# Megakernel of attention, scan layers and experts on eight cores: last pair's chain split, mean corrected after the down product, skip term and filters reordered on PE

## The chip, the cores and the metric

One Trainium2 chip, all 8 cores, one launch. Each core works on its own 4 of the 32 columns of x; the cores share nothing but HBM and exchange nothing. The metric is the device time of the slowest core in microseconds, the median of several runs.

## The reference

`x` is 64 steps x 32 columns x 1024. Three blocks are added to it in turn, each on the layer norm of its input. Cut to what matters:

```
x = x + xattn(norm(x), ctx)                       # 16 heads, 257 keys a row of x
x = x + attn(norm(x)):
      h = gelu(norm(x) @ w_down.T + b_down)       # 1024 -> 128
      h2 = hydra(hydra(h))                        # two layers with the same weights
      up = (h + a*h + (1-a)*h2) @ w_up.T + b_up
      returns norm(x) + up
x = x + ffn(norm(x)):                             # 4 experts of rank 16, best 2 gated by softmax

hydra(u): z, xBC, dt = u @ in_w.T
      xBC = silu(causal_conv7(xBC)); xs, B, C = xBC
      y = forward scan + backward scan            # 64 steps, 4 heads, state 16
      y = y + xs * (xs @ fcD.T + D)               # the skip term, a factor for each head and token
      y = y * silu(z); y = y * rsqrt(mean(y*y) + 1e-5) * norm_w
      returns y @ out_w.T
```

## The kernel before, in words

**Stream.** A core handles its 64 steps as 32 pairs (`PAIRS`). For each pair, 1 MB of ctx goes through a ring of five slots of `K`; PE multiplies it by WKV (L988), ACT copies (L807), PE makes scores (L1010) and turns the keys (L1015), DVE takes the maximum (L470), ACT the exponential (L814), DVE normalises (L480) and PE turns the probabilities (L1023) and weights the keys (`weighted`, L1041) into `CTX_PS`. The 257th key is kept apart: POOL copies each pair's last probability into a column of `PL` (`keep_last`, L397). For every four pairs (`GROUP`) PE turns PL (`lasts_by_pair`, L1030), DVE spreads the rows of the group into `PD` (`spread_lasts`, L487), PE adds their products to `CTX_PS` (`weighted_lasts`, L1049), and DVE copies the group into `CTXH` in four pieces (`keep_ctx`, L499). Tokens lie in two tiles of 128; the first is taken through the value products and the norm inside the loop over pairs, the second, tile 1, only after the last pair.

**After the last pair.** PE's order is written out by hand (L1145 to L1190). POOL adds up the rows of the weights WA (`weight_sums`, L381, L385), and PE multiplies the sum by a constant matrix, so that `WMEAN_PS` holds the mean of each weight column (L1169). The value products (`values_up`, L1056) give the attention's output, which DVE adds to X (`add_up`, L507). For tile 1 no normalised rows are made: `centred` (L513) subtracts the mean of the weights from WA, giving WN, in two halves; PE turns X itself (L981) and multiplies it by WN (`down`, L1063), and ACT scales each row by RSTD as it copies the result (`copy_down`, L836). DVE makes the statistics (L430, L435). PE turns the rows back (`inputs`, L1082) for ACT's gelu (L873). The 68 columns of the experts (`NA`, the low part) follow in `LOW_PS`. RSTD comes from POOL (L352), which makes `TAPW`, filter weights times projection weights (L410), just ahead of it, once four loads of scan weights have landed.

**A layer** (`for y in range(LAYERS)`). PE: projections DT and X0 (L1217, L1218), seven shifted products as a filter for B and C (`BC_PS` in GEN_PS) and for two groups of X1 (L1195), the gates Z (L1233), products of B and C (L1205), rows by time (`by_time`, L1247), segment sums (L1256), results (`results`, L1270), output product and mean square (`out_project`, L1280, L1284). DVE: softplus mixed with the filter of X0 (L575 to L620), decays (L608), products with the reach (`GM`, L626), scaled products, both ways added, the skip factor and its diagonal DG, and `with_skip` (L653) which adds DG to GH; then W = exp(segments) * GH (L659) and the gate (L666). ACT: silu of each part, exponentials, squares, Ln and Exp for the rsqrt. In layer 0, PE also does `linear_up` (L1070) and `linear_bias` (L1076), and DVE `with_bias` (L530), which adds `b_up` to X. In layer 1 PE does `rows_before` (L1289).

**Waits.** Every handover is a semaphore (`wait_ge`, `then_inc`); each engine takes its instructions in the order in which they are written. PSUM is eight banks under several names: `O_PS[0]` is `CTX_PS`, `O_PS[1]` is `CT_PS[0]`, `Y_PS` are C_PS, S_PS and CT_PS[1]. Scan tensors lie in slots of K, so rows of the trace print them as K. An fp32 matmul leaves two records in the trace, so "x16" is eight products.

## Time and profile before

| what | us |
|---|---|
| median of 3 runs (290.31 to 292.65) | 292.04 |
| the profiled execution | 288.25 |
| its span, slowest core (cores 280.8 to 286.4) | 286.4 |
| last piece of ctx on the critical chain landed at | 215.1 |

| engine | busy share of the span |
|---|---|
| PE | 88% |
| PE weight load | 59% |
| DVE | 37% |
| ACT | 28% |
| POOL | 10% |

DMA is busy at nine tenths or more until about 215 us and nearly idle after 230. The times of single instructions are those of this one execution; to compare with the median of the runs, add the difference between 292.04 and 288.25.

### The profile page before, as it was taken

How to read it: one execution, taken by the hardware profiler on the slowest of the kernel's cores; microseconds unless marked ns; L12 is line 12 of the kernel's file. 1: busy time of each engine (PE TensorE's matmuls, PEld its weight loads, DVE VectorE, ACT ScalarE, POOL GpSimd, SP SyncE). 2: the span in 40 equal slices, each digit the busy share in tenths (PEclk: the TensorE clock that was granted, in tenths of full speed). 3: DMA queues.
4: the chain of work that ended last, by engine and by line, in shares of the span. 5: the costliest groups of instructions: out<-in, count | busy, mean ns of one | idle time of the engine just before them, and what ended most of it. 6: DMA issues, size and time to landing. Idle time of an engine off the chain costs nothing.

```text
span 286.4 us, 5302 instructions; the slowest of 8 cores (280.8 to 286.4 us)
## 1 busy us (share of the span) xinstructions
PE 251.9 (88%) x2117; PEld 169.2 (59%) x2117; DVE 106.5 (37%) x320; ACT 80.5 (28%) x215; POOL 29.2 (10%) x99
## 2 busy tenths in 40 slices
PE   0389999999898898898899979998899899898994
PEld 0368556555555555555566546665556699896751
DVE  0613112421243141133225331431323449778542
ACT  1104121221121211122121212222122067765352
POOL 7200000000000000000000013000000720000020
PEclk9999999999999999999999979999999799999798
DMA  7999999999999999999999999999999800000003
GB/s 137 322 340 334 303 354 333 347 343 338 343 327 339 346 342 343 333 343 322 352 338 346 340 323 312 340 355 332 335 336 282 214 21 2 0 3 0 0 2 146
DMA packets 12856, 75.66 MB, mean 264 GB/s; under 512 B 1696, under 2 KB 2080, under 8 KB 4896
## 3 DMA queue, kind: packets, MB, share of 16 engines
q1 hardware_dynamic: 12832, 75.32, 79.2%
q8 instruction: 17, 0.28, 0.5%
q14 instruction: 7, 0.06, 0.1%
HBM read 74.27 MB, written 1.05 MB: 263 GB/s over the span
## 4 chain that ended last, share of the span: by engine, by line
DMA 49%; PE 40%; DVE 5%; ACT 2%; POOL 2%; issue 2%; SPq 1%; DVEq 0%; ACTq 0%
DMA K<-ctx 46%; PE CT_PS L988 15%; DMA X<-x 3%; PE S_PS L1010 2%; PE S_PS L1195 2%; PE CT_PS L1092 2%; PE CTX_PS L1041 1%; PE GEN_PS L1195 1%; PE S_PS L1056 1%; DVE K L643 1%; PE C_PS L1015 1%; PE S_PS L1099 1%; PE S_PS L981 1%; POOL WSUM L381 1%; PE CT_PS L1063 1%
## 5 line engine op out<-in xcount | busy, mean ns | idle before, releaser
L988 PE MATMUL CT_PS<-K,WKV 128*64 128x256 f32 x1024 | 125.5, 387 | 14.0 <-DMA K<-ctx 13.0
L988 PEld LDWEIGHTS CT_PS<-K,WKV 128*64 128x64 f32 x1024 | 72.2, 138 | 49.2 <-ACT CT L807 11.0
L470 DVE TENSOR_REDUCE NEGMAX<-S_PS 128x1 f32<-128x257 f32 x32 | 13.5, 420 | 94.0 <-PE S_PS L1010 94.0
L814 ACT ACTIVATE PR<-S_PS,NEGMAX 128x257 f32<-128x257 f32 x32 | 15.3, 477 | 96.7 <-DVE NEGMAX L470 96.7
L807 ACT COPY CT<-CT_PS 128x256 f32<-128x256 f32 x32 | 11.9, 373 | 53.6 <-PE CT_PS L988 53.6
L397 POOL COPY PL<-PR 128x1 f32<-128x1 f32 x32 | 5.9, 184 | 181.6 <-DVE PR L480 181.6
L1010 PE MATMUL S_PS<-CT,QB 128*128 128x257 f32 x64 | 21.7, 421 | 0.1
L1010 PEld LDWEIGHTS S_PS<-CT,QB 128*128 128x128 f32 x64 | 9.6, 190 | 9.6 <-issue 9.2
L487 DVE TENSOR_TENSOR PD<-PT_PS,CONSTS 32x512 f32<-32x512 f32 x8 | 5.4, 679 | 26.0 <-PE PT_PS L1030 26.0
L1041 PE MATMUL CTX_PS<-PT,C 128*64 128x64 f32 x256 | 14.5, 234 | 0.0
L1023 PEld LDWEIGHTS PT_PS<-CONSTS,PR 128*128 128x128 f32 x64 | 6.5, 143 | 13.0 <-issue 9.2
L1023 PE MATMUL PT_PS<-CONSTS,PR 128*128 128x128 f32 x64 | 14.1, 302 | 0.0
L1041 PEld LDWEIGHTS CTX_PS<-PT,C 128*64 128x64 f32 x256 | 10.0, 136 | 5.3 <-issue 5.2
L473 DVE COPY C<-C_PS 128x256 f32<-128x256 f32 x32 | 13.2, 412 | 0.0
L820 ACT COPY PT<-PT_PS 128x256 f32<-128x256 f32 x32 | 11.9, 373 | 1.6 <-PE PT_PS L1023 1.1
L981 PE MATMUL S_PS<-CONSTS,XN 128*128 128x128 f32 x8 | 1.9, 424 | 11.8 <-DVE XN L444 11.8
L1015 PE MATMUL C_PS<-CONSTS,CT 128*128 128x128 f32 x64 | 12.2, 273 | 0.0
L480 DVE TENSOR_SCALAR PR<-PR,RSUM 128x257 f32<-128x257 f32 x32 | 11.4, 356 | 1.1
L1015 PEld LDWEIGHTS C_PS<-CONSTS,CT 128*128 128x128 f32 x64 | 9.0, 140 | 3.3
L499 DVE COPY CTXH<-CTX_PS 64x128 f32<-64x128 f32 x32 | 9.2, 288 | 3.0 <-PE CTX_PS L1049 2.7
L981 PEld LDWEIGHTS S_PS<-CONSTS,XN 128*128 128x128 f32 x8 | 1.6, 224 | 11.8 <-issue 11.8
L430 DVE BATCH_NORM_STATS2 STATS<-X 128x6 f32<-128x512 f32 x8 | 5.1, 683 | 8.2 <-DMA X<-x 8.2
...
## 6 DMA issues: line engine op xcount, KB each, us to landing
...
```

The lines of the kernel that those rows point to most:

```text
L470: V.reduce_max(NEGMAX[:, i % 2:i % 2 + 1], S_PS[i % 2][:, 0:NKV], AX.X, negate=True).then_inc(max_made, 1)
L473: V.tensor_copy(C[:, i % 3, :, :].rearrange("p a b -> p (a b)"), C_PS[:, 0:KMAIN]).then_inc(c_copied, 1)
L480: V.tensor_scalar(PR[:, i % 2, :], PR[:, i % 2, :], RSUM[:, one], None, ALU.mult).then_inc(probs_made, 1)
L499: last = V.tensor_copy(CTXH[odd * LKV:(odd + 1) * LKV, t, :, at:at + 2 * GROUP * NB].rearrange("p h (j a b) -> p h j a b", a=2, b=NB)[:, : ...
L807: A.copy(CT[:, i % 2, 0:KMAIN], CT_PS[i % 2][:, 0:KMAIN]).then_inc(ct_copied, 1)
L814: A.activation(PR[:, i % 2, :], S_PS[i % 2][:, 0:NKV], ACT.Exp, bias=NEGMAX[:, one], scale=1.0, accum_out=SUMS[:, one]).then_inc(exp_made, 1)
L820: A.copy(PT[:, i % 2, :, :].rearrange("p a b -> p (a b)"), PT_PS[:, 0:KMAIN]).then_inc(pt_copied, 1)
L988: last = mm(CT_PS[i % 2][c * LKV:(c + 1) * LKV, 0:KMAIN], WKV[:, e, :], K[:, i % SLOTS, e, c, :], start=e == 0, stop=e == EC - 1)
L1010: mm(S_PS[i % 2][:, 0:NKV], QB[:, i, :, :].rearrange("p a n -> p (a n)"), CT[:, i % 2, :], start=True, stop=True).then_inc(s_filled, 1)
L1015: last = tr(C_PS[:, c * P:(c + 1) * P], CT[:, i % 2, c * P:(c + 1) * P], IDENT)
L1023: last = tr(PT_PS[:, c * P:(c + 1) * P], PR[:, i % 2, c * P:(c + 1) * P], IDENT)
L1041: last = mm(CTX_PS[part, n * QW:(n + 1) * QW], C[:, i % 3, c, part], PT[:, i % 2, c, part], start=n == c == 0, stop=False, skip_group_chec ...
```

## The change

Five things are changed.

1. *Last pair.* The turning of PL is done twice in the last group: once for pairs 28 to 30 ahead of the last probabilities, into C_PS, once for pair 31, into S_PS[0]; POOL's last `keep_last` waits for the first. DVE spreads each part by itself (192 and 64 columns), and PE adds the large part before `weighted(31)`. The four copies into CTXH are shared, two on DVE, two on ACT. `WMEAN_PS` moves to C_PS and its product behind the value products; the gelu table is loaded earlier.
2. *Mean.* For tile 1, X is multiplied by WA as it is. ACT copies WMEAN to SBUF, and DVE subtracts WMEAN times 1024 times the row's mean from the result (`shifted_rows`), while the factor RSTD comes in as a diagonal matrix (`DIAG`) by which `inputs(1)` multiplies instead of the identity. The low part is corrected later (`shifted_low`). WN is now made for the 68 columns of the low part only, by one subtraction of 8 x 68 from SBUF.
3. *with_bias(0)* moves from behind the decays of layer 0 to ahead of the layers, and waits for the load of `b_up` alone, which now counts with `mid_w_loaded`.
4. *Layers, PE.* `gates` comes behind the filter of B and C, `products` ahead of the second group of X1. The skip term is added on PE: `skips` multiplies by DG into the bank into which `results` then adds W's product; `with_skip` is gone, and DVE's order is changed to suit. The mean squares get banks of their own (`MS_PS` = C_PS, S_PS[0]), and PE does both of them ahead of the second group's output product.
5. *Layers, ACT.* The silu table is loaded ahead of the wait, the gates' silu goes before those of X1, the copy of XT before the exponential, and the two Ln before the two Exp.

The core of the diff:

```diff
@@ POOL
+                if i == PAIRS - 1:
+                    pool.wait_ge(plt_filled, PAIRS // GROUP)
                 pool.tensor_copy(PL[:, i:i + 1], PR[:, i % 2, KMAIN:NKV]).then_inc(pl_kept, 1)
@@ DVE
-                for a in range(2):
+                for a in range(2) if i < PAIRS - 1 else range(1):
                     for odd in range(2):
+                        last = V.tensor_copy(*ctx_places(g, a, odd))
+            def centred():
+                dve.wait_ge(down_kept, 2)
+                V.tensor_tensor(WN[:, :, 0:NA], WA[:, :, DM:], WMEAN[:, DM:].unsqueeze(1).broadcast_to([P, EC, NA]), ALU.subtract).then_inc(wn_made, 1)
+            def row_scales():
+                dve.wait_ge(rstd_made, 2 * TILES)
+                V.tensor_scalar(DIAG[:, :], IDENT, RSTD[:, 1, 1:2], None, ALU.mult).then_inc(scales_made, 1)
+                dve.wait_ge(scales_made, 1)
+                V.tensor_scalar(SHIFTS[:, 1:2], SHIFTS[:, 0:1], RSTD[:, 1, 1:2], None, ALU.mult).then_inc(scales_made, 1)
+            def shifted_rows():
+                dve.wait_ge(down_filled, 2)
+                V.scalar_tensor_tensor(HR[:, 1, 0:DM], WMEAN[:, 0:DM], SHIFTS[:, 0:1], CT_PS[1][:, 0:DM], ALU.mult, ALU.add).then_inc(rows_made, 1)
...
             for half in range(2):
-                centred(half)
                 add_up(1, half, S_PS[half])
             stats(1, 1)
+            row_shifts()
+            centred()
+            row_scales()
+            shifted_rows()
+            with_bias(0)
...
-                if y == 0:
-                    with_bias(0)
                 reaching_products(y)
-                for g in range(GROUPS):
-                    scaled_products(y, g)
-                    both_ways(y, g)
-                    skip_factors(y, g)
-                    skip_diagonals(y, g)
-                    with_skip(y, g)
-                for g in range(GROUPS):
-                    kernel_of_steps(y, g)
+                scaled_products(y, 0)
+                both_ways(y, 0)
+                skip_factors(y, 0)
+                skip_diagonals(y, 0)
+                skip_factors(y, 1)
+                scaled_products(y, 1)
+                both_ways(y, 1)
+                kernel_of_steps(y, 0)
+                skip_diagonals(y, 1)
+                kernel_of_steps(y, 1)
@@ ACT
+            act.wait_ge(group_filled, PAIRS // GROUP)
+            for odd in range(2):
+                last = A.copy(*ctx_places(PAIRS // GROUP - 1, 1, odd))
+            last.then_inc(ctx_copied, 1)
+            A.preload_act_table_set("gelu_and_others")
+            copy_xt2(1, 0, PT_PS)
             copy_down(0, GEN_PS, NW)
-            A.preload_act_table_set("gelu_and_others")
-            copy_down(1, CT_PS[1], DM)
+            copy_xt2(1, 1, CTX_PS)
+            act.wait_ge(wmean_filled, 1)
+            A.copy(WMEAN, WMEAN_PS[:, 0:NW]).then_inc(down_kept, 1)
@@ PE
             def inputs(t, out):
-                pe.wait_ge(hr_made, t + 1)
-                tr(out[:, 0:P], HR[:, t, 0:DM], IDENT).then_inc(ht_filled, 1)
+                if t == 0:
+                    pe.wait_ge(down_kept, 1)
+                else:
+                    pe.wait_ge(scales_made, 2)
+                    pe.wait_ge(rows_made, 1)
+                mm(out[:, 0:P], HR[:, t, 0:DM], DIAG[:, :] if t else IDENT, start=True, stop=True).then_inc(ht_filled, 1)
...
-            pe.wait_ge(wn_made, 2)
+            inputs(0, H_PS[0])
             for half in range(2):
                 pe.wait_ge(xt2_copied, 3 + half)
                 down(1, CT_PS[1], half * EC // 2, (half + 1) * EC // 2, 0, DM, down_filled)
-            inputs(0, H_PS[0])
-            down(1, LOW_PS, 0, EC // 2, DM, NW, low_filled)
+            down(1, LOW_PS, 0, 3, DM, NW, low_filled)
             inputs(1, H_PS[1])
-            down(1, LOW_PS, EC // 2, EC, DM, NW, low_filled)
+            down(1, LOW_PS, 3, EC, DM, NW, low_filled)
...
                 filtered([BC_PS[g * L:g * L + NBC, 0:GT] for g in range(GROUPS)], P, NBC, y, range(GROUPS)).then_inc(bc_filled, 1)
+                gates(y)
                 for g in range(GROUPS):
+                    if g == 1:
+                        products(y)
                     filtered([X1_PS[g][:, 0:GT]], 0, P, y, [g], 0 if g else EARLY_TAPS[y]).then_inc(x1_filled[g], 1)
...
-                for g in range(GROUPS):
-                    results(y, g)
-                for g in range(GROUPS):
-                    out_project(y, g)
+                skips(y, 0)
+                results(y, 0)
+                skips(y, 1)
+                results(y, 1)
+                out_project(y, 0)
+                mean_squares(y, 0)
+                mean_squares(y, 1)
+                out_project(y, 1)
```

How the instructions stand, first on PE behind the last pair's scores, before the change (PL holds the last probabilities, PR the others, PD the spread rows, CTXH the attention's result, WVU the value weights):

```order
L1063 MATMUL GEN_PS<-WA,XNT 128x196 x3
L1023 MATMUL PT_PS<-CONSTS,PR 128x128 x2
L1063 MATMUL GEN_PS<-WA,XNT 128x196 x2
L1030 MATMUL PT_PS<-CONSTS,PL 32x128
L1041 MATMUL CTX_PS<-PT,C 64x64 x4
L1049 MATMUL CTX_PS<-PD,CLT 64x256 x2
L1063 MATMUL GEN_PS<-WA,XNT 128x196
L1169 MATMUL CT_PS0<-WSUM,EMEANS 128x196
L1056 MATMUL S_PS0<-WVU,CTXH 128x128 x4
L1056 MATMUL S_PS1<-WVU,CTXH 128x128 x4
```

and after it:

```order
L1121 MATMUL GEN_PS<-WA,XNT 128x196 x2
L1088 MATMUL C_PS<-CONSTS,PL 32x128
L1121 MATMUL GEN_PS<-WA,XNT 128x196 x2
L1073 MATMUL PT_PS<-CONSTS,PR 128x128 x2
L1088 MATMUL S_PS0<-CONSTS,PL 32x128
L1107 MATMUL CTX_PS<-PD,CLT 64x192 x2
L1099 MATMUL CTX_PS<-PT,C 64x64 x4
L1107 MATMUL CTX_PS<-PD,CLT 64x64 x2
L1121 MATMUL GEN_PS<-WA,XNT 128x196 x2
L1115 MATMUL S_PS0<-WVU,CTXH 128x128 x4
L1115 MATMUL S_PS1<-WVU,CTXH 128x128 x4
L1236 MATMUL C_PS<-WSUM,EMEANS 128x196
```

The turning of PL stands twice, once on each side of the last probabilities (PR), the large part of PD's product goes ahead of the one with PT, and the product with WSUM now follows the value products.

On DVE from the copies of CTXH to the first instruction of layer 0, before:

```order
L499 COPY CTXH<-CTX_PS 64x8x4x4 x4
L513 TENSOR_TENSOR WN<-WA,CT_PS0 128x4x196
L507 TENSOR_TENSOR X<-X,S_PS0 128x512
L513 TENSOR_TENSOR WN<-WA,CT_PS0 128x4x196
L507 TENSOR_TENSOR X<-X,S_PS1 128x512
L430 BN_STATS STATS<-X 128x6 x2
L435 BN_AGGR MV<-STATS 128x2
L575 TENSOR_TENSOR SP<-PT_PS,SMALLS 128x16
```

and after:

```order
L518 COPY CTXH<-CTX_PS 64x8x4x4 x2
L524 TENSOR_TENSOR X<-X,S_PS0 128x512
L524 TENSOR_TENSOR X<-X,S_PS1 128x512
L445 BN_STATS STATS<-X 128x6 x2
L450 BN_AGGR MV<-STATS 128x2
L534 TENSOR_SCALAR SHIFTS<-MV 128x1
L529 TENSOR_TENSOR WN<-WA,WSUM 128x8x68
L539 TENSOR_SCALAR DIAG<-CONSTS,RSTD 128x128
L541 TENSOR_SCALAR SHIFTS<-SHIFTS,RSTD 128x1
L546 SCALAR_TENSOR_TENSOR HR<-WSUM,SHIFTS,CT_PS1 128x128
L568 TENSOR_TENSOR X<-X,K 128x1024
```

The two subtractions of 4 x 196 are gone from between the additions to X; one of 8 x 68, DIAG, two shifts, the corrected rows and the bias addition (X<-X,K 128x1024) follow the statistics.

On DVE in layer 0 from behind the decays to W (GM, GH, DG and W are printed as K, GD is the skip factor), before:

```order
L530 TENSOR_TENSOR X<-X,K 128x1024
L626 TENSOR_TENSOR K<-CT_PS0,CONSTS 128x256
L643 TENSOR_TENSOR K<-DT,K 128x512
L647 TENSOR_TENSOR K<-K 128x256
L632 TENSOR_TENSOR GD<-CT_PS1,SMALLS 128x4
L637 TENSOR_TENSOR K<-GD,CONSTS 128x256
L653 TENSOR_TENSOR K<-K 128x256
L643 TENSOR_TENSOR K<-DT,K 128x512
L647 TENSOR_TENSOR K<-K 128x256
L632 TENSOR_TENSOR GD<-CT_PS0,SMALLS 128x4
L637 TENSOR_TENSOR K<-GD,CONSTS 128x256
L653 TENSOR_TENSOR K<-K 128x256
```

and after:

```order
L675 TENSOR_TENSOR K<-CT_PS0,CONSTS 128x256
L692 TENSOR_TENSOR K<-DT,K 128x512
L696 TENSOR_TENSOR K<-K 128x256
L681 TENSOR_TENSOR GD<-CT_PS1,SMALLS 128x4
L686 TENSOR_TENSOR K<-GD,CONSTS 128x256
L681 TENSOR_TENSOR GD<-CT_PS0,SMALLS 128x4
L692 TENSOR_TENSOR K<-DT,K 128x512
L696 TENSOR_TENSOR K<-K 128x256
L702 TENSOR_TENSOR K<-K 128x256
L686 TENSOR_TENSOR K<-GD,CONSTS 128x256
L702 TENSOR_TENSOR K<-K 128x256
```

The bias addition no longer precedes the first product; each group has one addition of 128x256 less, and both skip factors, which need by_time's banks (CT_PS), stand ahead of the second group's scaled products.

## Rows read from the trace of the kernel before

**Rows 1.** The cores: us from first to last instruction, mean granted clock of PE

```profile
core 6: 286.4 us, clock 0.978
```

**Rows 2.** DVE of core 6 in time: start, us, engine, line, operation, [idle before <-releaser]

```profile
221.67 0.36 DVE L480 TENSOR_SCALAR PR<-PR,RSUM 128x257 f32<-128x257 f32 x1
223.38 0.68 DVE L487 TENSOR_TENSOR PD<-PT_PS,CONSTS 32x512 f32<-32x512 f32 x1 [1.36 <-PE PT_PS L1030]
224.81 1.19 DVE L499 COPY CTXH<-CTX_PS 64x128 f32<-64x128 f32 x4 [0.75 <-PE CTX_PS L1049]
```

**Rows 3.** PE of core 6 in time, from the weight sums to the layers

```profile
225.89 0.83 PE L1169 MATMUL CT_PS<-WSUM,EMEANS 128*128 128x196 f32 x2 [0.59 <-POOL WSUM L385]
226.51 3.39 PE L1056 MATMUL S_PS<-WVU,CTXH 128*128 128x128 f32 x16
...
235.21 0.34 PE L1217 MATMUL PT_PS<-INW,U 128*128 128x8 f32 x2
```

**Rows 4.** PE of core 0 in time, the same place and the end of layer 1

```profile
223.87 0.60 PE L1169 MATMUL CT_PS<-WSUM,EMEANS 128*128 128x196 f32 x2 [0.59 <-POOL WSUM L385]
...
231.30 1.01 PE L1063 MATMUL CTX_PS<-WN,XNT 128*128 128x68 f32 x8
232.14 0.34 PE L1217 MATMUL PT_PS<-INW,U 128*128 128x8 f32 x2
...
262.15 0.27 PE L1270 MATMUL C_PS<-K 64*64 64x64 f32 x2 [1.26 <-DVE K L659]
...
267.20 0.63 PE L1322 MATMUL S_PS<-LIN,HF 128*128 128x69 f32 x4
```

**Rows 5.** Stretches of core 6: busy us of each engine, PEclk, DMA share, GB/s

```profile
224.00:226.70 2.70, 1.99 (x9) 1.31 (x10) 1.22 (x5) 0.00 (x0) 1.68 (x3) 0.89 0.90 227
226.70:230.00 3.30, 3.30 (x20) 3.30 (x19) 2.51 (x4) 0.00 (x0) 2.80 (x1) 0.57 0.55 194
263.00:265.20 2.20, 0.96 (x3) 0.13 (x1) 2.10 (x7) 0.76 (x2) 0.00 (x0) 1.00 0.00 0
267.00:268.00 1.00, 1.00 (x7) 1.00 (x6) 0.74 (x4) 0.23 (x2) 0.00 (x0) 0.54 0.00 0
```

**Rows 6.** POOL of core 0 in time

```profile
226.18 2.81 POOL L410 TENSOR_TENSOR TAPW<-TAPB,INW 128x1232 f32<-128x1232 f32 x1 [2.36 <-DMA OWT<-owt]
...
229.36 0.55 POOL L352 TENSOR_TENSOR RSTD<-VE,MHALF 128x1 f32<-128x1 f32 x1
```

**Rows 7.** POOL of core 6 in time

```profile
227.11 2.80 POOL L410 TENSOR_TENSOR TAPW<-TAPB,INW 128x1232 f32<-128x1232 f32 x1 [1.28 <-DMA OWT<-owt]
```

**Rows 8.** Core 4 in time, PE and POOL

```profile
222.78 0.60 PE L1169 MATMUL CT_PS<-WSUM,EMEANS 128*128 128x196 f32 x2 [0.60 <-POOL WSUM L385]
...
223.71 2.82 POOL L410 TENSOR_TENSOR TAPW<-TAPB,INW 128x1232 f32<-128x1232 f32 x1 [0.97 <-DMA OWT<-owt]
```

**Rows 9.** PE of core 6 in time, layers 0 and 1

```profile
237.84 3.38 PE L1195 MATMUL S_PS<-U,TAPW 128*128 128x128 f32 x28
...
247.84 0.27 PE L1270 MATMUL C_PS<-K 64*64 64x64 f32 x2 [0.38 <-DVE K L659]
...
248.41 0.22 PE L1270 MATMUL CT_PS<-K 64*64 64x64 f32 x2
...
265.23 0.27 PE L1270 MATMUL C_PS<-K 64*64 64x64 f32 x2 [1.26 <-DVE K L659]
...
271.62 0.56 PE L1322 MATMUL S_PS<-LIN,HF 128*128 128x69 f32 x4
```

**Rows 10.** DVE of core 6 in time, layers 0 and 1

```profile
241.34 1.22 DVE L530 TENSOR_TENSOR X<-X,K 128x1024 f32<-128x1024 f32 x1
242.79 0.43 DVE L626 TENSOR_TENSOR K<-CT_PS,CONSTS 128x256 f32<-128x256 f32 x1 [0.23 <-PE CT_PS L1205]
...
260.18 0.42 DVE L626 TENSOR_TENSOR K<-CT_PS,CONSTS 128x256 f32<-128x256 f32 x1 [0.92 <-PE CT_PS L1205]
```

**Rows 11.** ACT of core 6 in time, the silu behind the last filter of layer 1

```profile
258.65 0.37 ACT L897 ACTIVATE K<-S_PS,SMALLS 128x128 f32<-128x128 f32 x1 [0.63 <-PE S_PS L1195]
```

More of the change, by code:

```diff
@@ L719, in _ @@
                     with_bias(1)
+                    shifted_low()
             def mix(t):
@@ L925, in _ @@
                     act.wait_ge(ms_filled[g], y + 1)
-                    A.activation(RS[:, g, :], O_PS[g][:, GT:2 * GT], ACT.Ln, bias=EPSC[:, :]).then_inc(ms_ln[g], 1)
+                    A.activation(RS[:, g, :], MS_PS[g][:, 0:GT], ACT.Ln, bias=EPSC[:, :]).then_inc(ms_ln[g], 1)
+                for g in range(GROUPS):
                     act.wait_ge(ms_ln[g], y + 1)
@@ L1257, in segments, with by_head @@
                 last.then_inc(seg_filled[g], 1)
[L1259 to L1264 removed]
+            def by_head(y, g, kernel, first, last_one):
                 for k in range(FT):
```

183 lines of the change are left out of this document (105 added, 78 removed).

## Prediction

> **What bounds the kernel now.** Read first the cores: the slowest is core 6, 286.4 us [rows 1]. The execution took 288.25 us, 1.85 more than that span, and the median of the runs shown is 292.04; I sum against the execution and move the median by the same amount. The page puts the first three quarters on the stream of ctx, which the change leaves as it is. What can move is the tail behind it, about 70 us, in which PE, DVE and ACT hand work to each other. I read it engine by engine in order of time, then the clock by stretch.
>
> In the last pair's chain DVE has the probabilities at 221.67 + 0.36 = 222.03, but starts PD only at 223.38, and the copies to CTXH end at 226.00 [rows 2]. PE waits 0.59 for the weight sums, does WMEAN at 225.89 and starts the value products (L1056) at 226.51; the layers' first product (L1217) comes at 235.21 [rows 3]. On core 0 L1169 stands at 223.87 and L1217 at 232.14: 8.27 us at full clock [rows 4]. On core 6 it takes 9.32, since the granted clock is 0.57 from 226.7 to 230 [rows 3, 5]. POOL builds TAPW beside this: it waits for a load until 227.11 on core 6, 226.18 on core 0, and needs 2.8 us; only behind it comes RSTD, done at 229.91 on core 0 [rows 6, 7]. In the layers PE waits for DVE ahead of the results (L1270): 0.38 us in layer 0, 1.26 in layer 1 [rows 9].
>
> **The last pair's chain.** The transposition for pairs 28 to 30 goes ahead of the last probabilities; only pair 31's follows. DVE starts the first PD at 222.05; 384 of 512 columns of a 0.68 us instruction [rows 2] are about 0.5: 222.6. PL's copy and the second transposition end by then too, the small PD by 222.95. PE does the large part of the last rows, weighted(31), and the small part, some 0.9 us of work: the group is filled at about 223.65. Four copies took 1.19 [rows 2]; two on DVE beside two on ACT take 0.6 to 0.75: 224.4. Weight matmuls cover PE's wait. WMEAN stands behind the value products now, and its sums were there by 225.89 [rows 3], before those end at 226.15. So the value products start at 224.4 instead of 226.51: **-2.1**. If ACT's copies cost double, -1.6.
>
> **From the value products to the layers.** Two WN instructions leave the path, and the down product waits for XNT alone. A PE record with a full load of 128 columns comes each 0.107 to 0.115 us (28 of L1195 in 3.2, eight of the low part in 0.84 [rows 4, 9]); one of 196 columns each 0.16. PE's work to L1217 is then 16 value records 1.75, WMEAN 0.35, eight transposing records 0.9, weight matmuls 0.65, the down product 1.75, the low part 1.7, the inputs 0.2: 7.3, with small waits 7.45. From 224.4: 231.85 at full clock.
>
> But a new wait is laid in. The second input is multiplied by DIAG, which needs RSTD, which stands behind TAPW in POOL's queue; before, RSTD came in time. From TAPW's start to RSTD is 3.73 us [rows 6]. Behind it DVE makes DIAG, a shift and the shifted rows: no row shows these, but a 257-column tensor_scalar is 0.36 [rows 2], so three small ones take 0.45 to 1.05 in a row; I take 0.7. Then PE does the input and five of eight low chunks, 5/4 of 0.84 [rows 4]: 1.2 with the handover. So L1217 cannot start before TAPW's start + 5.65 (5.4 to 6.0). Behind the waiting DIAG stand the bias addition and softplus on DVE, behind the waiting input the five chunks on PE.
>
> Core 6: 227.11 + 5.65 = 232.75. If its slow stretch comes again, PE loses some 1.7 us in it, since PE is full there now: 233.55. I take that: **-1.65** (at full clock -2.45). A full-clock core gains 8.27 - 5.65 = 2.62 less TAPW's lag behind L1169; over the eight cores the lag runs from 0.93 (core 4) to 2.31 (core 0) [rows 4, 6, 8], so the gain from 1.7 to 0.3, and six of the eight lie near 1.1, gain 1.5.
>
> The Trainium skill (GPSIMD Engine Reference, Key points) says that GpSimd shares its SBUF interfaces with VectorE and contends when VectorE reads two SBUF inputs. The new WN subtraction reads WA and WMEAN from SBUF and runs beside TAPW, where the old ones read PSUM; TAPW is 2.80 to 2.82 in the rows, beside instructions with one SBUF input or none [rows 6 to 8], so they do not decide it.
>
> **Layer 0.** DVE loses with_bias, 1.22 us (moved ahead, beside PE's five chunks, done before softplus can start), and with_skip twice, each the 256 columns of L626's 0.43; it is free at 241.34 instead of 242.56 [rows 10]. The B-C products now precede the last filter (1.6 us, half of L1195's records [rows 9]), so GM can start at 241.4 instead of 242.79 [rows 10], in the old frame. But by_time now waits for the silu of the last filter, 0.37 on ACT [rows 11] and two handovers, 0.5 in all, PE empty. Here DVE's gain of some 0.8 at W buys nothing, since linear_up fills PE up to the results: it ended at 247.84 - 0.38 = 247.46 and now ends at 247.96. Each skip group has 16 records like the results, whose 32 came between 247.84 and 248.45, 16 in 0.3 with their drain; I take 0.25 [rows 9]. So the results' end, and with it the output product and layer 1, moves by 0.12 + 0.25: **+0.35**. If the skip products did not overlap like the results, up to 0.5 each: +0.6.
>
> **Layer 1.** Nothing but rows_before fills PE here. DVE was free at 259.26 and waited 0.92 for GM [rows 10]. Now GM starts at once, DVE then waits for XT (the last filter's silu) till about 261.25 and ends W of group 0 at 263.55, of group 1 at 264.4, against 265.2. PE had done rows_before at 265.23 - 1.26 = 263.97; with 0.5 for the silu that is 264.45, and skips and results go without a wait. 0.8 earlier, less the skip group: **-0.55**. Behind it the mean squares of both groups go ahead of the second output product: 0.45 leaves one chain and 0.3 (an Exp more ahead) comes in, -0.15 more where the clock is full. In core 6's slow stretch from 267 (0.54 [rows 5]) PE is the bound and it is nothing.
>
> The silu table load, issued earlier, hides beside the B-C filter and lets the products come in time. The copies of WMEAN and HR on ACT and shifted_low on DVE lie beside PE's work. BUP is waited for only at about 232 and was issued before the stream's end; were it late, softplus would be.
>
> **Sum.** Core 6: -1.65 + 0.35 - 0.55 = -1.85. A usual full-clock core: -1.5 + 0.35 - 0.7 = -1.85; core 0 only -0.65. I take -1.9: 286.35 for the profiled execution, 290.1 for the median.
>
> **Rivals.**
> Clock regained. Before the late slow stretch PE did only 0.96 of 2.2 us of work, within it the wait of 1.26 [rows 5, 9], which the change removes. Core 0, not slowed, needs 5.05 us from L1270 to L1322 [rows 4], core 6 6.39 [rows 9]: 1.35 more, -3.25, 288.8. For it: most of what preceded the fall is gone. Against: a wait of 0.5 comes into each layer.
>
> TAPW slowed by the port. The subtraction's 0.7 us is the most that two inputs on DVE can add to TAPW, and through it to L1217: -1.2, 290.8. For it only the overlap, against it that TAPW is steady. That is the rule above at full price.
>
> The new wait costs the clock, and the kernel is slower. Place: PE after three low chunks, idle till DIAG, some 2 us on a core like core 0 (PE alone would be at L1217 at about 229.8, the bound is 226.18 + 5.65 = 231.83), 1 us on others. If the clock falls behind it, filters and products that bind layer 0 run slow: 0.43 of 3.3 us lost by rows 5 is 1.4, up to 1.7; I take 1.55. On a core like core 0: -0.65 + 1.55 = +0.9, 292.9. It decides from a lag of about 2 us, where the head gains under 0.6, and if such a core is the slowest; with a usual lag -0.3 remains. For it: PE was 1.99 of 2.7 us busy ahead of the fall at 226.7 [rows 5]. Against: the waits of 1.26 in layer 1 were on core 0 too, and it kept its clock there.
>
> The Trainium skill (TensorE: Matmul & The Clock Gate, What's actually happening) says that the throttled state is the default and activity releases it: this speaks for the first rival and the third at once, and against neither.
>
> **How the numbers follow.** The sum as worked: 0.50, its own range 289.0 to 291.2. Clock regained 0.27. New wait costs the clock, with a usual lag (-0.3) 0.11, slower 0.06. Port 0.06. About 1%, 2.9 us, is what a measurement of this kernel tells from no change. Faster by over 1%: the 0.27 and the edge of the first case, 0.29. Slower by over 1% needs three times the slow case's 0.9: 0.04. The rest, 0.67, is within. The range reaches to the clock rival and the lesser slow cases: 288.2 to 292.0.
>
> **What would show it.** Right: value products 2.4 us after the last probabilities instead of 4.5; PE empty ahead of the second input, DVE behind RSTD, L1217's successor 5.65 us after TAPW's start; linear_up up to the results in layer 0; no wait before the results of layer 1, and 0.5 before by_time in both. Wrong: no wait for DIAG (the head gains 2.4), TAPW above 3 us, filters at half clock in layer 0, no slow stretch late on any core, skip groups over 0.4 us, or one of the copies of CTXH on ACT over 0.5.

## The result

The changed kernel takes 289.45 us in the median of 20 runs, the kernel before 290.38 in 20 runs beside them. The ratio of the two is 1.0086 (95% interval 1.006 to 1.0112): slower by about 2.5 us. (The ratio leaves out executions that a lower clock on one half of the chip, a die, made over 1% longer; the two plain medians hold such executions, and that is why they stand the other way round.) The two profiled executions, 288.25 and 289.98, are 1.7 apart. In two later sessions the same kernel gave 1.0081 (1.0054 to 1.0109) and 1.0069 (1.003 to 1.0108).

The predicted time of 290.1 lies 0.65 above the median of 289.45 and inside its range, but that is luck. The base of 292.04 was a median of three runs and lay 1.7 us above that of twenty, and the plain medians moved by -0.9 where -1.9 was forecast. The change itself, by the ratio, was forecast at -1.9 us and came out at +2.5.

The profiled execution took 289.98 us. Lines have shifted: the value products are L1115 now, the first projection (L1217 before) L1280, the filter (L1195) L1258, the results L1332, POOL's TAPW L425 and RSTD L365. The cores:

```profile
core 2: 288.0 us, clock 0.972
...
core 4: 281.9 us, clock 0.998
...
core 6: 287.6 us, clock 0.889
```

Core 2 is the slowest. Cores 6 and 7 ended late because they came late out of the stream, most of which they ran at a granted clock of 0.81; they had their last probabilities at 226.3 and 225.3 us, the others at 219.3 to 221.8. Behind the stream they are the two fastest. So I compare what comes behind the last probabilities (the end of DVE's last normalisation, L495).

PE of core 2, from the value products to the results of layer 0, in order of time, as in [rows 3, 4]:

```profile
224.51 2.04 PE L1115 MATMUL S_PS<-WVU,CTXH 128*128 128x128 f32 x16
...
228.72 1.95 PE L1121 MATMUL CT_PS<-WA,XNT 128*128 128x128 f32 x16
230.51 0.78 PE L1121 MATMUL CTX_PS<-WA,XNT 128*128 128x68 f32 x6
233.34 0.46 PE L1144 MATMUL S_PS<-DIAG,HR 128*128 128x128 f32 x2 [2.05 <-DVE HR L546]
...
235.04 0.53 PE L1280 MATMUL PT_PS<-INW,U 128*128 128x8 f32 x2
...
236.99 3.09 PE L1258 MATMUL GEN_PS<-U,TAPW 128*48 128x128 f32 x28
...
246.19 1.14 PE L1313 MATMUL CT_PS<-TURN,K 128*128 128x132 f32 x8 [0.55 <-ACT K L947]
...
250.72 0.27 PE L1332 MATMUL C_PS<-K 64*64 64x64 f32 x2
```

The values start 2.7 us behind the last probabilities (221.8), near the 2.4 that was forecast. The low part's first three chunks end at 231.3, and then PE is empty for 2.05 us: the second input (L1144) waits for the corrected rows. What follows is slow: the filter of B and C takes 3.09 us. On core 4 it takes 1.67. The stretches of core 2 (busy us of PE, PEld, DVE, ACT, POOL; PEclk; DMA share; GB/s), to be read beside [rows 5]:

```profile
231.00:233.30 2.30, 0.29 (x3) 0.15 (x2) 1.59 (x5) 0.00 (x0) 1.98 (x5) 1.00 0.02 7
233.30:237.00 3.70, 3.66 (x22) 3.46 (x22) 1.46 (x4) 1.68 (x3) 0.00 (x0) 0.64 0.00 0
237.00:240.10 3.10, 3.10 (x30) 2.77 (x29) 3.00 (x13) 1.89 (x4) 0.00 (x0) 0.50 0.00 0
267.50:269.00 1.50, 1.30 (x65) 1.02 (x64) 0.90 (x4) 0.08 (x1) 0.00 (x0) 1.00 0.04 11
```

PE does 0.29 of 2.3 us of work, and behind that its clock is granted at 0.64 and then 0.50, the lower of the two levels (1.2 of 2.4 GHz). The last stretch is layer 1 at the results: the clock is whole. POOL and DVE of core 2, where PE is empty, as in [rows 6, 7]:

```profile
228.44 2.79 POOL L425 TENSOR_TENSOR TAPW<-TAPB,INW 128x1232 f32<-128x1232 f32 x1 [2.83 <-DMA OWT<-owt]
231.19 0.68 POOL L370 TENSOR_TENSOR VE<-MV,EPSC 128x1 f32<-128x1 f32 x1
231.95 0.55 POOL L365 TENSOR_TENSOR RSTD<-VE,MHALF 128x1 f32<-128x1 f32 x1
```

```profile
228.75 0.15 DVE L534 TENSOR_SCALAR SHIFTS<-MV 128x1 f32<-128x1 f32 x1
229.30 2.52 DVE L529 TENSOR_TENSOR WN<-WA,WSUM 128x544 f32<-128x544 f32 x1 [0.39 <-ACT WSUM L916]
232.53 0.29 DVE L539 TENSOR_SCALAR DIAG<-CONSTS,RSTD 128x128 f32<-128x128 f32 x1 [0.71 <-POOL RSTD L365]
232.74 0.21 DVE L541 TENSOR_SCALAR SHIFTS<-SHIFTS,RSTD 128x1 f32<-128x1 f32 x1
232.86 0.34 DVE L546 SCALAR_TENSOR_TENSOR HR<-WSUM,SHIFTS,CT_PS 128x128 f32<-128x128 f32 x1
```

TAPW starts when OWT has landed and takes its 2.8 us. The subtraction for WN, which takes 0.73 us when nothing disturbs it (experiments below), takes 2.52 and ends at 231.82, 0.59 behind TAPW's end. VE, which was to come at once behind TAPW, takes 0.68 and ends as WN does. So RSTD ends 4.06 us behind TAPW's start, not 3.73, and DIAG, the shift and the rows follow only then.

The four phases of each core, from the starts of such rows. Head: end of the last probabilities to the first projection. Layer 0: to the first projection of layer 1. Layer 1: to MID's first product (L1322 before, L1402 now). Tail: to ACT's last instruction.

| kernel, cores | wait ahead of input 2 | head | layer 0 | layer 1 | tail | sum |
|---|---|---|---|---|---|---|
| before, cores 0, 1, 4, 5 | 0 | 12.13 | 17.39 | 17.67 | 12.22 | 59.4 |
| before, cores 2, 6 | 0 | 13.18 | 17.39 | 19.03 | 12.15 | 61.7 |
| before, cores 3, 7 | 0 | 12.13 | 17.39 | 19.2 | 12.22 | 60.9 |
| after, cores 6, 7 | 0 | 10.78 | 17.80 | 16.90 | 12.15 | 57.6 |
| after, core 4 | 0.71 | 11.58 | 17.79 | 16.90 | 12.15 | 58.4 |
| after, core 3 | 1.19 | 12.34 | 17.80 | 16.90 | 12.15 | 59.2 |
| after, core 0 | 1.57 | 12.77 | 19.37 | 16.90 | 12.15 | 61.2 |
| after, core 5 | 2.05 | 12.92 | 19.40 | 16.90 | 12.15 | 61.4 |
| after, core 1 | 2.37 | 13.97 | 20.25 | 16.90 | 12.15 | 63.3 |
| after, core 2 | 2.05 | 13.24 | 20.67 | 16.90 | 12.15 | 63.0 |

This table is the result in small. Where PE does not wait, the change is worth 1.8 us against an undisturbed core of before and 4.1 against its slowest. Where it waits 1.57 us or longer, the wait and the slow stretch behind it take that back, 1.8 to 3.9 us more than an undisturbed core of before, and the time of the kernel is that of its slowest core. Core 2 of after against core 6 of before: the head is 13.24 against 13.18, layer 0 is 20.67 against 17.39, layer 1 is 16.90 against 19.03. What the change gives in layer 1 is spent in layer 0, and nothing comes in from the head.

In the layers there is no wait ahead of the results on any core (1.26 in layer 1 before [rows 9]), and a wait of 0.55 ahead of by_time (L1313) in both, as forecast:

```profile
263.98 1.14 PE L1313 MATMUL CT_PS<-TURN,K 128*128 128x132 f32 x8 [0.55 <-ACT K L947]
...
267.64 0.27 PE L1332 MATMUL C_PS<-K 64*64 64x64 f32 x2
```

### The profile page after: what moved, and what is told of

The parts are those of the page before. It is cut to its first block, busy times and chain, and to the rows that moved or that the text cites. A ratio compares the mean times of both kernels' runs of the same rounds, so it can differ in the third digit from the quotient of the medians.

```text
span 288.0 us, 5442 instructions; the slowest of 8 cores (281.9 to 288.0 us)
## 1 busy us (share of the span) xinstructions
PE 253.2 (88%) x2188; PEld 170.7 (59%) x2188; DVE 106.5 (37%) x319; ACT 80.7 (28%) x217; POOL 29.8 (10%) x99
## 4 chain that ended last, share of the span: by engine, by line
PE 49%; DMA 36%; SPq 8%; POOL 2%; DVE 2%; ACT 2%; issue 1%; ACTq 0%; DVEq 0%
DMA K<-ctx 27%; PE CT_PS L1038 20%; DMA OWT<-owt 7%; PE S_PS L1060 3%; PE S_PS L1258 2%; DMA X<-x 2%; PE CT_PS L1154 2%; SPq L340 2%; PE CTX_PS L1099 2%; PE GEN_PS L1258 2%; SPq L321 1%; PE PT_PS L1073 1%; PE C_PS L1065 1%; POOL TAPW L425 1%; SPq L334 1%
## 5 line engine op out<-in xcount | busy, mean ns | idle before, releaser
L501 DVE TENSOR_TENSOR PD<-PT_PS,CONSTS 32x512 f32<-32x512 f32 x7 | 4.7, 678 | 24.0 <-PE PT_PS L1080 24.0
L1065 PE MATMUL C_PS<-CONSTS,CT 128*128 128x128 f32 x64 | 12.5, 277 | 0.0
L495 DVE TENSOR_SCALAR PR<-PR,RSUM 128x257 f32<-128x257 f32 x32 | 11.4, 356 | 1.1
L518 DVE COPY CTXH<-CTX_PS 64x128 f32<-64x128 f32 x30 | 8.6, 288 | 3.1 <-PE CTX_PS L1107 2.8
L493 DVE RECIPROCAL RSUM<-SUMS 128x1 f32<-128x1 f32 x32 | 5.2, 164 | 7.7 <-ACT PR L858 7.5
```

Source lines behind the costliest of these rows:

```text
L495: V.tensor_scalar(PR[:, i % 2, :], PR[:, i % 2, :], RSUM[:, one], None, ALU.mult).then_inc(probs_made, 1)
L1065: last = tr(C_PS[:, c * P:(c + 1) * P], CT[:, i % 2, c * P:(c + 1) * P], IDENT)
```

## The experiments

Each diff is against the changed kernel unless it says otherwise. Ratios are to the kernel before on the same chip, with 95% intervals; e1 to e4, e5 to e8 and e9 to e12 share a chip each, and the changed kernel itself was not run beside e5 to e8. Waits and layer times are of one profiled execution each.

| run | ratio | interval | wait ahead of input 2, by core | layer 0 |
|---|---|---|---|---|
| e1 changed kernel again | 1.0081 | 1.0054, 1.0109 | 0.67, 0 x5, 2.14, 3.00 | 17.80 x6, 20.17, 21.12 |
| e2 busy gap | 0.9994 | 0.9971, 1.0016 | 0.85 at most | 17.80 x8 |
| e3 WN late | 1.0008 | 0.9975, 1.004 | 0 to 1.94 | 17.8 x6, 19.41, 20.50 |
| e4 scale first | 1.0105 | 1.0075, 1.0135 | 1.98 x7, 0 | 17.79 x2, 19.4 to 21.0 x6 |
| e5 taps behind the rows | 0.9924 | 0.9892, 0.9957 | 0 x8 | 18.17 x8 |
| e6 e5 and segments first | 0.987 | 0.9802, 0.9938 | 0 x8 | 17.52 x8 |
| e7 mean undone | 1.0032 | 0.9982, 1.0082 | 0.28 at most | 17.79 x8 |
| e8 e7, taps behind rstd | 0.9986 | 0.9942, 1.003 | 0.28 at most | 18.60 x7, 20.16 |
| e9 WN from PSUM | 1.0003 | 0.9944, 1.0062 | 0 to 2.33 | 17.80 x6, 19.77, 20.97 |
| e10 scan weights early | 0.9926 | 0.987, 0.9982 | 0.41 at most | 17.80 x8 |
| e11 e10 and segments first | 0.9842 | 0.9742, 0.9941 | 0 x8 | 17.14 x8 |
| e12 changed kernel again | 1.0069 | 1.003, 1.0108 | 0.52, 1.95, 0 x6 | 17.80 x7, 19.40 |

**e1 and e12: the changed kernel again,** unaltered, beside the others.

> The changed kernel unaltered, for the spread of its eight cores. Theory A (the new wait for DIAG behind TAPW sets the head, and the slow clock stretch that follows it in layer 0 eats the gain): the second input waits 0.7 to 2.4 us on every core whose PE ran the stream at full clock, and layer 0 takes 17.8 us from its first to layer 1's first projection where no slow stretch falls, 19.4 to 20.7 where one does; cores with the longer waits are the slowed ones. Layer 1 to MID 16.9 on all cores. Rival B (the slow stretch in layer 0 was an accident of one execution): 17.8 on nearly all cores whatever the wait.

> The changed kernel itself, unaltered, on the same chip and in the same rounds as e9 to e11. Expected: ratio to the kernel before 1.005 (1.000 to 1.011), the second input waiting 1.2 to 3 us on two or more cores and those cores slow in layer 0. If it comes out below 1.000 here, the sign of the change depends on the chip.

Both came out slower than before, with the same pattern: the cores that wait long are those slow in layer 0. The wait that e1 expected on every core was missing on five of eight, and e12 had one core with a long wait, core 1, where two or more were expected: OWT landed early enough on the others. Which cores have the long wait changes from run to run, with the landing of OWT. The sign is the same on the two chips of these runs.

**e2: is it the gap that costs the clock?**

```diff
+            keep_busy(S_PS[1], 8)
             inputs(1, H_PS[1])
```

> Eight products of the identity (2.0 us of PE work at full clock) into an idle PSUM bank stand ahead of the second input, so that PE works where it waited; nothing else changes and the output is the same. Theory A: the head does not get shorter (0 to +1.3 us on cores whose wait was under 2 us), but layer 0 takes 17.8 us on all or all but one core, where one to four cores took 19.4 to 20.7; time 1 us or more under the changed kernel. Rival C (what the clock follows is the filters or the layers' own waits, not this gap): slow stretches in layer 0 stay on some three or four cores, and the time is that of the changed kernel or 0.5 to 1 us above.

Eight products that nobody reads fill 2.0 us of PE ahead of the second input. PE of core 1:

```profile
232.42 2.00 PE L1026 MATMUL S_PS<-CONSTS 128*128 128x128 f32 x16
235.15 0.46 PE L1144 MATMUL S_PS<-DIAG,HR 128*128 128x128 f32 x2 [0.72 <-DVE HR L546]
...
237.55 1.67 PE L1259 MATMUL GEN_PS<-U,TAPW 128*48 128x128 f32 x28
```

The filter is back to 1.67 us and layer 0 to 17.80 on all eight cores. This gave back 0.9%, although the head is now 12.5 to 13.6 us on every core, where a core without a wait had 10.8. So it is the gap that costs the clock, and that is a loss of its own beside the wait.

**e3 and e9: why RSTD is 4.06 us behind TAPW's start.** In e3, `centred` comes behind the corrected rows.

```diff
             row_shifts()
-            centred()
             row_scales()
             shifted_rows()
+            centred()
```

> The subtraction that makes WN (two SBUF inputs) goes behind the shifted rows instead of ahead of DIAG, so it no longer runs beside TAPW. Theory D (DVE's two-input instruction and POOL's TAPW shut each other out: the subtraction took 1.2 to 2.5 us instead of 0.6 and the small VE on POOL behind it 0.68 instead of 0.19): TAPW start to RSTD falls from 4.05 to 3.6 us, VE back to 0.19, the subtraction to 0.6, the wait ahead of the second input 0.45 to 0.5 us shorter on every core. Rival E (VE is slow because the statistics come late or because POOL is slow behind TAPW): VE stays at 0.68, the wait stays. Total: -0.5 us, within what the runs can tell only just.

In e9 it stays in its place, and only the mean is read from PSUM:

```diff
-   ... WA[:, :, DM:], WMEAN[:, DM:].unsqueeze(1) ...
+   ... WA[:, :, DM:], WMEAN_PS[:, DM:NW].unsqueeze(1) ...
```

> The changed kernel with one operand moved: the DVE subtraction that makes WN reads the mean from its PSUM bank and not from the copy in SBUF; same place in DVE's order, same wait. Theory D (it is the two SBUF inputs that shut the subtraction out while GpSimd's tap product runs): WN takes 0.6 to 0.8 us on every core also where it starts inside the tap product, VE 0.19 us, TAPW's start to rstd 3.57 us instead of 4.05, waits ahead of the second input shorter by 0.4 to 0.5 us for the same taps; the rest of the wait stays, so the time is within 1 us of the changed kernel's. Rival: the subtraction is stretched again (over 1.2 us where it starts inside the tap product) and VE takes 0.6 us or more: then it is not the place of the operand.

POOL and DVE of core 2 of e9:

```profile
226.78 2.80 POOL L425 TENSOR_TENSOR TAPW<-TAPB,INW 128x1232 f32<-128x1232 f32 x1 [3.10 <-DMA OWT<-owt]
229.54 0.19 POOL L370 TENSOR_TENSOR VE<-MV,EPSC 128x1 f32<-128x1 f32 x1
```

```profile
227.39 0.72 DVE L529 TENSOR_TENSOR WN<-WA,C_PS 128x544 f32<-128x544 f32 x1 [0.40 <-ACT WSUM L916]
230.39 0.29 DVE L539 TENSOR_SCALAR DIAG<-CONSTS,RSTD 128x128 f32<-128x128 f32 x1 [2.28 <-POOL RSTD L365]
```

WN starts 0.61 us into TAPW here too, and takes 0.72: with one SBUF input less it isn't held up, and VE is 0.19. On the cores where OWT landed late, seven in each run, TAPW's start to RSTD's end is 3.56 to 3.59 (on the eighth it is 4.06 without any clash, since there TAPW starts early and RSTD waits for the statistics). So the second SBUF input costs 0.47 us of wait. The Trainium skill (SBUF — State Buffer, SBUF: two separate sides) says that DVE and GpSimd share one pair of SBUF ports under an exclusive lock, taken by a DVE instruction with two SBUF inputs against a GpSimd instruction that reads SBUF, and that whoever comes second stands still for the other's whole instruction. By that rule, the traces agree: WN stood behind TAPW, then VE behind WN. Both runs stay level with before, since the larger part of the wait, TAPW's late start, is still there. But beside the changed kernel on the same chips (1.0081 and 1.0069) both are some 0.7% lower, 2 us, where e3's expectation had 0.5. The 0.47 us alone does not account for that. That shorter waits also keep the clock on more cores is likely but not shown, as one profiled execution of each run has two fallen cores in e3 and e9 and two and one in e1 and e12; and the intervals of e9 and e12 overlap.

**e4 and e5: RSTD ahead of TAPW.** In e4 POOL's TAPW goes behind RSTD at once, with PE's wait for it moved to the first filter and `with_bias(0)` to behind W of layer 0.

```diff
+            rstd(1, 1)
             pool.wait_ge(scan_w_loaded, 64)
             pool.tensor_tensor(TAPW...).then_inc(taps_and_shift, 1)
-            rstd(1, 1)
             shifts(1)
```

> POOL makes RSTD ahead of TAPW; with_bias(0) goes behind W of layer 0 (where DVE waits for the results) so that it does not meet TAPW; PE waits for TAPW ahead of the first filter, not ahead of the first projection. Theory A: the wait ahead of the second input falls to 0.3 us or less, the first projection comes about 10.0 us after the last probabilities (11.6 to 14.0 with the change, 12.1 before), the filter then waits 0.3 to 1.5 us for TAPW, layer 0 at full clock on most cores, and the time is 1.5 to 3 us under the changed kernel. Rival F (PE merely waits at the filter for TAPW what it saved at the input, and the clock falls there): first projection at 10.0 but layer 0 longer by as much, slow stretches as before, time within 0.5 us of the changed kernel.

A miss, and the most instructive one. Core 0 of e4, POOL and DVE:

```profile
230.06 0.55 POOL L365 TENSOR_TENSOR RSTD<-VE,MHALF 128x1 f32<-128x1 f32 x1
230.58 3.09 POOL L426 TENSOR_TENSOR TAPW<-TAPB,INW 128x1232 f32<-128x1232 f32 x1
```

```profile
230.30 0.73 DVE L529 TENSOR_TENSOR WN<-WA,WSUM 128x544 f32<-128x544 f32 x1 [0.40 <-ACT WSUM L917]
230.94 2.81 DVE L539 TENSOR_SCALAR DIAG<-CONSTS,RSTD 128x128 f32<-128x128 f32 x1
233.67 0.20 DVE L541 TENSOR_SCALAR SHIFTS<-SHIFTS,RSTD 128x1 f32<-128x1 f32 x1
233.80 0.33 DVE L546 SCALAR_TENSOR_TENSOR HR<-WSUM,SHIFTS,CT_PS 128x128 f32<-128x128 f32 x1
```

DIAG, a 128x128 tensor_scalar with one SBUF tensor as input, 0.28 us elsewhere, takes 2.81 and ends with TAPW. TAPW for its part took 3.09, not 2.8, as WN had started 0.28 us ahead of it. So RSTD was early and DIAG late: the wait of 1.98 was made anew, on seven cores. On core 4 OWT landed a microsecond later, DIAG was through before TAPW began, and there was no wait. The same section of the Trainium skill counts DVE's two-port modes among what takes the lock; whether DIAG runs in one no run here shows directly. In e5, POOL waits for the corrected rows as well, and the rest is as in e4:

```diff
+            rstd(1, 1)
+            shifts(1)
+            pool.wait_ge(rows_made, 1)
             pool.wait_ge(scan_w_loaded, 64)
```

> The changed kernel with GpSimd's tap product moved behind rstd, the shifts and the correction of the second tile's rows (it waits for those rows), with_bias(0) moved to after kernel_of_steps(0, 1) and PE's wait for the taps moved to the first B-C filter. Theory E (what costs in the head is that the tap product stands in a row with the DVE instructions and with rstd: whichever of the two engines comes second waits for the whole of the other's instruction): no DIAG and no WN stretched, DIAG 0.28 and WN 0.73 us; the wait ahead of the second input at most 0.3 us on all cores, proj0-PR 10.8 to 11.1, proj1-proj0 17.8 and MID-proj1 16.9 on all cores; time 288.1 us (12.5 to 10.8 us of the head against the busy-gap run of 289.8). Rival F (the two-input instruction is slow for a reason of its own, as DMA arrival): DIAG or WN stretched again and a wait of 1 to 2 us, time 290 us or more. Rival G (the tap product, now late, holds the first B-C filter): a wait ahead of L1289's filters of over 0.3 us and proj0-to-proj1 above 18.2 us.

No wait ahead of the second input on any core, a head of 10.8 us on five, up to 11.66 on the others (core 5 waited 0.82 us for WA's load before the values), and 0.76% faster than before. Rival G had a part: the first filter waits 0.31 us for TAPW, 0.37 in layer 0:

```profile
230.38 0.46 PE L1146 MATMUL S_PS<-DIAG,HR 128*128 128x128 f32 x2
...
233.16 1.67 PE L1259 MATMUL GEN_PS<-U,TAPW 128*48 128x128 f32 x28 [0.31 <-POOL TAPW L428]
```

**e10: the cause at its root.** TAPW waits for four loads. They stood behind 0.5 MB of WUPN in SP's queue. Moved ahead of it, and ahead of SP's wait for a free slot:

```diff
+            sp.dma_start(CONSTS[:, P:], d["consts"]).then_inc(scan_w_loaded, 16)
+            sp.dma_start(INW[:, :], d["inw"]).then_inc(scan_w_loaded, 16)
+            sp.dma_start(TAPB...).then_inc(scan_w_loaded, 16)
+            sp.dma_start(OWT[:, :, :], d["owt"]).then_inc(scan_w_loaded, 16)
             sp.wait_ge(ct_filled, PAIRS - SLOTS + 1)
             sp.dma_start(WUPN[:, :, :], d["wupn"]).then_inc(mid_w_loaded, 16)
             sp.dma_start(BUPC[:, :], d["bupc"]).then_inc(mid_w_loaded, 16)
-            sp.dma_start(CONSTS[:, P:], d["consts"]).then_inc(scan_w_loaded, 16)
-            sp.dma_start(INW[:, :], d["inw"]).then_inc(scan_w_loaded, 16)
-            sp.dma_start(TAPB...).then_inc(scan_w_loaded, 16)
-            sp.dma_start(OWT[:, :, :], d["owt"]).then_inc(scan_w_loaded, 16)
```

> The changed kernel with the four transfers of the scan's weights (consts, inw, taps, owt) issued ahead of those of wupn and bupc and ahead of SP's wait for a free slot of K; nothing else. Theory B (the wait is owed to the tap product's start, and that to the DMA of its weights): TAPW starts within 0.3 us of the end of the weight sums on all cores (3.8 us behind the last probabilities), is over before MV is made, DIAG and WN and VE keep their short times, no wait ahead of the second input of over 0.3 us, proj0-PR 10.8, proj1-proj0 17.8 and MID-proj1 16.9 on all cores; ratio to the kernel before 0.991. Rival: what is moved ahead delays the last pairs' contexts by 0.5 us or more or the wait only moves to another transfer: time within 0.5 us of the changed kernel's.

Nearly as expected: TAPW starts on five cores at the end of the weight sums, on cores 0, 4 and 7 it still waits 0.7 to 1.2 us for OWT, which leaves PE a wait of 0.41 on core 4. Core 2:

```profile
222.23 1.69 POOL L398 TENSOR_TENSOR WSUM<-WSUM 128x392 f32<-128x392 f32 x2
223.88 2.81 POOL L425 TENSOR_TENSOR TAPW<-TAPB,INW 128x1232 f32<-128x1232 f32 x1
227.12 0.19 POOL L370 TENSOR_TENSOR VE<-MV,EPSC 128x1 f32<-128x1 f32 x1 [0.43 <-DVE MV L450]
```

```profile
229.53 0.46 PE L1144 MATMUL S_PS<-DIAG,HR 128*128 128x128 f32 x2
...
231.93 1.67 PE L1258 MATMUL GEN_PS<-U,TAPW 128*48 128x128 f32 x28
...
239.16 1.14 PE L1313 MATMUL CT_PS<-TURN,K 128*128 128x132 f32 x8 [0.55 <-ACT K L947]
```

No other edit than an earlier place for four loads, and the sign turns: 0.9926 (e12, the changed kernel beside it, 1.0069). How much is owed to the order of the loads and how much to their being issued before SP's wait was not run apart. On cores 3, 5 and 6 the values still start 3.0 to 3.8 us behind the last probabilities, a second late load. Core 5:

```profile
218.74 0.93 PE L1121 MATMUL GEN_PS<-WA,XNT 128*128 128x196 f32 x4 [1.01 <-DMA WA<-wa]
```

In the one trace of the kernel before no core waits for it.

**e6 and e11: the wait of 0.55 in the layers.** The segment products of one group go ahead of by_time, in both layers, upon e5 and upon e10. (e6's expectation puts the wait down to the decays; the rows name L947, the silu of the last filter.)

```diff
+                segments(y, 0)
                 by_time(y)
-                for g in range(GROUPS):
-                    segments(y, g)
+                segments(y, 1)
```

> The kernel of e5 and beside it segments(y, 0) ahead of by_time(y) in both layers, so that the 0.55 us that PE waits for ScalarE's decays ahead of by_time is filled by the two segment products. Theory: the wait of 0.55 us goes in both layers, proj1-proj0 17.8 -> 17.2 to 17.5 and MID-proj1 16.9 -> 16.3 to 16.6, time 0.5 to 1.1 us under e5. Rival: by_time's products are late by what is put ahead of them and the gates wait for them: proj1-proj0 and MID-proj1 within 0.1 us of e5's, time the same as e5's.

> The kernel of e10 with segments(y, 0) ahead of by_time(y) in both layers, as in e6. Expected: 0.6 to 0.65 us less in each layer (proj1-proj0 17.1 to 17.2, MID-proj1 16.25), ratio to the kernel before 0.986 to 0.988, 1.3 us under e10. Rival: in this kernel by_time's products are what the gates wait for, as they aren't late for the taps any more: under 0.3 us a layer.

Layer 0 loses 0.65 us and layer 1 0.65 (16.90 to 16.25) in both pairs. In e11 no row of by_time carries a wait:

```profile
239.90 1.06 PE L1313 MATMUL CT_PS<-TURN,K 128*128 128x132 f32 x8
...
241.70 1.97 PE L1128 MATMUL PT_PS<-WN,K 128*128 128x69 f32 x16
```

e11 is the fastest of all, 0.9842: head 10.78, layers 17.14 and 16.25, tail 12.14, 56.3 in sum, within 0.2 us on all cores, where e6 has 56.7. Its interval (0.9742 to 0.9941) is wide and overlaps those of e5, e6 and e10, so the order among these four is that of their phases more than of their times.

**e7 and e8: the mean part undone.** WN is again all 196 columns, subtracted from the PSUM bank, ACT scales the copy, `inputs` turns it back; WMEAN is again ahead of the values. e8 has TAPW behind RSTD too.

```diff
-                mm(out[:, 0:P], HR[:, t, 0:DM], DIAG[:, :] if t else IDENT, ...)
+                tr(out[:, 0:P], HR[:, t, 0:DM], IDENT).then_inc(ht_filled, 1)
...
+            pe.wait_ge(wsum_step, WSUM_STEPS)
+            mm(WMEAN_PS[:, 0:NW], EMEANS[:, :], WSUM[:, 0, :], ...)
             pe.wait_ge(ctx_copied, PAIRS // GROUP + 1)
             values_up(...)
```

> The changed kernel with its mean part undone: WN again 672 columns made by two DVE halves from PSUM, the second tile's product of WN, rstd applied by ScalarE's copy, no DIAG and no corrected rows; the chain of the last pair and the layers stay as changed. Theory H (the tap product ahead of rstd is the wait, with either form of the mean): the values still start 2.7 us after the last probabilities, the second input waits 1 to 2.5 us on the cores whose taps come late, TAPW's start to rstd 3.6 us as nothing on DVE has two SBUF inputs there, slow clock in layer 0 on those cores; time 290.0 us (289 to 291). Rival I (the mean part is what takes back the chain's gain): no wait of over 0.5 us, proj1-proj0 17.8 on all cores, time 288.3 us.

> The kernel of e7 with the tap product behind rstd and the shifts, and PE's wait for the taps at the first B-C filter. Theory H: no wait on rstd of over 0.5 us on any core, proj0-PR 10.9 to 11.6 (ScalarE's scaled copy of 0.3 to 0.4 us stands in the chain where DIAG's 0.28 us stood), proj1-proj0 17.8 and MID-proj1 16.9 on all cores, time 288.4 us, within 0.6 us of e5. Rival: the mean form of the change is worth 1 us or more by itself, time 289.5 us or more.

Both expectations missed. The values start 4.29 us behind the last probabilities, not 2.7, just where they started before. PE and POOL of core 0 of e7:

```profile
224.04 0.60 PE L1229 MATMUL C_PS<-WSUM,EMEANS 128*128 128x196 f32 x2 [0.97 <-POOL WSUM L398]
224.48 1.95 PE L1114 MATMUL S_PS<-WVU,CTXH 128*128 128x128 f32 x16
```

```profile
222.30 1.69 POOL L398 TENSOR_TENSOR WSUM<-WSUM 128x392 f32<-128x392 f32 x2
224.42 2.81 POOL L425 TENSOR_TENSOR TAPW<-TAPB,INW 128x1232 f32<-128x1232 f32 x1 [0.43 <-DMA OWT<-owt]
229.25 1.06 POOL L370 TENSOR_TENSOR VE<-MV,EPSC 128x1 f32<-128x1 f32 x1 [2.02 <-DVE MV L450]
230.40 0.55 POOL L365 TENSOR_TENSOR RSTD<-VE,MHALF 128x1 f32<-128x1 f32 x1
```

and DVE of the same core:

```profile
229.09 1.18 DVE L570 TENSOR_TENSOR X<-X,K 128x1024 f32<-128x1024 f32 x1
```

WMEAN waits 0.97 us for the weight sums, and the values stand behind it. So the split of the last pair's chain is worth nothing by itself: PE waited for the weight sums before as well (0.59 us at L1169 [rows 3, 4]), and with the split it only waits longer for them. It is the new place of WMEAN, behind the values, that lets the split count; e7 undoes it as a piece of the mean part. As a measure of the mean part's own cost the two runs don't serve, since I left `with_bias(0)` right behind the statistics: it has two SBUF inputs, DVE took it first (229.09 to 230.27), and VE stood 1.06 us till it was over. So either engine can be the one that waits. They show one thing more: with the mean made as before, layer 1 is 16.90 on all eight cores of both, so the mean part is not what removed the late slow stretch. What is left is the layers' part, which took out the wait of 1.26; no run undoes that part alone.

## Why the prediction was wrong

- **Last pair's chain: -2.1, measured -1.6.** The values came at 2.72 us behind the last probabilities, not 2.4; they had been at 4.3 (4.48 on core 6 alone). The term was mis-sized at one place: the second PD waits for the turning of PL, which stands behind two other transposing products on PE. The copies on DVE and ACT took 0.58, near the 0.6 counted. DVE of core 1 of the changed kernel:

```profile
220.23 0.28 DVE L501 TENSOR_TENSOR PD<-S_PS,CONSTS 32x128 f32<-32x128 f32 x1 [0.45 <-PE S_PS L1088]
```

- **The head's work: too small by 0.6.** 7.45 us from the values to the first projection was the estimate, 8.06 is what it takes without a wait (10.78 less 2.72). In e10 it is in two terms: 2.0 us of turned X and weight products between WMEAN and the down product, where 1.55 was counted, and 1.88 for the values instead of 1.75. So the most that the head could gain against a full-clock core was 1.35, before any wait.
- **The new wait: right in place, too small in size.** TAPW's start + 5.65 was the bound; without the lock it is 5.80 (e9, core 0), with it 6.26. The lock's 0.46 is the port rival's mechanism, which I had rated at 0.06 and put at the wrong instruction: TAPW keeps its 2.8 us where it starts first, WN stands behind it and VE behind WN. (Where WN had started first, TAPW was the longer one: 3.09 in e4, 3.21 on core 7 of e1.) I read from TAPW's steady 2.8 us that nothing would happen, when it is the one that comes second that stands still.
- **The step that failed** is the weighing in "A full-clock core gains ... six of the eight lie near 1.1, gain 1.5". With it fell the term of -1.65 for the head, which came out at +0.1 on the slowest core, and with it fell the clock behind the wait, which the sum put at nothing and which cost that core 2.9 us in layer 0 (20.67, where a core that kept its clock took 17.80). TAPW started 4.8 to 6.2 us behind the last probabilities before, and 3.8 to 7.0 after. A head without a wait needs it by 4.5 (10.78 less 6.26). By the rows of before every core was over that, by 0.3 to 1.6, and two of them, cores 0 and 7, by 1.6 (the prediction names core 0 alone; core 7's lag behind L1169 is 2.23); in the run after, five were over it by 1.6 or more. I took the usual core for a quantity that counts on the slowest: the core whose load is late is late by that itself, and the maximum over eight finds it. The case "slower, if such a core is the slowest", rated at 0.06, is the one that came.
- **The clock: two rivals came true at once.** "Clock regained" held for layer 1 on all cores of all thirteen profiled executions with the change's layers (19.03 and 19.2 to 16.90, and 16.25 in e6 and e11). "The new wait costs the clock" held in layer 0: 1.6 to 3.3 us on the cores with the long wait that fell, where I had 1.55, and on some up to 0.7 us more ahead of it (core 1 above: 7.00 us from TAPW's start to the first projection, not 6.26). I had given each a case of its own, as if one excluded the other, while the places are 30 us apart. With the change's head, 17 of the 18 profiled cores that waited 1.30 us or longer fell, and none that waited 1.19 or less. But core 7 of e4 waited 1.98 and kept its clock, and a core of e8 fell behind a wait of 0.75 ahead of its first filter, where seven with the same wait did not: the length of the wait alone doesn't settle it.
- **Layer 0: +0.35, measured +0.41. Layer 1: -0.7, measured -0.77** at full clock. Both by the mechanism that was named; e6 and e11 show that the wait for the silu is all of layer 0's loss and more.

What stays open: how much the mean part costs or gains by itself, and what decides between cores with the same wait whether the clock falls. Open too is whether the change itself makes OWT land later. TAPW started up to 6.2 us behind the last probabilities before and up to 7.0 and 7.8 with the change (the run above and e1), but SP issues the loads in the same order in both, and before has one trace.
